# A decoder layer on one core: the convolution of the attention stage regrouped in PSUM and reordered

**Profile.** The page is one execution under the profiler, slowest core; times in us unless marked ns, Lnnn a source line. Parts: engine busy times, 40 slices in busy tenths (PEclk is TensorE's granted clock), DMA queues, the critical chain, the costliest instruction groups (busy, mean ns, idle before and its releaser), DMA issues.

```text
span 2328.3 us, 30928 instructions
## 1 busy us (share of the span) xinstructions
PE 2209.8 (95%) x11244; PEld 1075.5 (46%) x11244; DVE 1473.4 (63%) x2437; ACT 822.6 (35%) x1233; POOL 381.0 (16%) x245
## 2 busy tenths in 40 slices
PE   6887888888999999999999999999999999999998
PEld 3454444444544444444444444444444444444443
DVE  7887999999355364472836547283654756666663
ACT  3442333332133253352524335252433432333321
POOL 4667654663000000000000000000000021111110
PEclk9998989989899999999999999999999999999999
DMA  7432433441220000000101000010000210010010
GB/s 259 135 116 97 154 109 117 157 164 52 103 72 5 19 1 1 23 15 1 38 1 37 1 21 18 1 37 1 37 1 24 86 41 37 36 36 36 36 38 36
DMA packets 70333, 127.73 MB, mean 55 GB/s; under 512 B 5190, under 2 KB 30284, under 8 KB 69196
## 3 DMA queue, kind: packets, MB, share of 16 engines
q1 hardware_dynamic: 67772, 113.63, 13.9%
q0 software_dynamic: 1152, 8.39, 1.0%
q10 hardware_dynamic: 1296, 4.20, 0.4%
HBM read 88.39 MB, written 37.81 MB: 54 GB/s over the span
## 4 chain that ended last, share of the span: by engine, by line
PE 75%; DVE 9%; issue 5%; ACT 1%; DMA 0%; DVEq 0%; SPq 0%; ACTq 0%
PE bank L160 17%; PE bank L161 17%; PE bank L162 17%; PE bank L1888 9%; PE bank L1874 9%; DVE arena L1237 2%; DVE arena L1219 2%; PE bank L1678 1%; DVE arena L1242 1%; DVE arena L1264 1%; DVE arena L1198 1%; DVE arena L1194 1%; DVE arena L1272 1%; ACT arena L930 1%; PE bank L234 1%
## 5 line engine op out<-in xcount | busy, mean ns | idle before, releaser
L160 PE MATMUL bank<-arena 128*128 128x512 f16 (+1 forms) x2456 | 902.5, 373 | 52.6 <-DVE arena L1219 45.0
L161 PE MATMUL bank<-arena 128*128 128x512 f16 (+1 forms) x2456 | 901.9, 372 | 0.0
L162 PE MATMUL bank<-arena 128*128 128x512 f16 (+1 forms) x2456 | 899.4, 371 | 0.0
L160 PEld LDWEIGHTS bank<-arena 128*128 128x128 f16 x2456 | 240.5, 99 | 329.9 <-DVE arena L1219 50.6
L162 PEld LDWEIGHTS bank<-arena 128*128 128x128 f16 x2456 | 239.5, 99 | 281.6 <-issue 14.2
L161 PEld LDWEIGHTS bank<-arena 128*128 128x128 f16 x2456 | 239.5, 99 | 269.0 <-issue 13.2
L1394 DVE TENSOR_TENSOR arena<-arena 128x512 f32<-128x512 f32 x184 | 127.4, 692 | 349.6 <-ACT arena L1002 349.6
L833 POOL TENSOR_TENSOR arena<-arena 128x512 f32<-128x512 f32 x32 | 48.7, 1549 | 1634.2 <-DMA arena<-b 1313.3
L1002 ACT ACTIVATE arena<-bank,key_bias 128x512 f32<-128x512 f32 x200 | 137.4, 687 | 402.5 <-PE bank L162 402.5
L1874 PE MATMUL bank<-arena 128*128 128x512 f16 x1024 | 239.1, 379 | 0.0
L1888 PE MATMUL bank<-arena 128*128 128x512 f16 x1024 | 238.0, 379 | 0.0
(11 more groups left out here) (176 smaller groups left out, 1952.5 us busy)
## 6 DMA issues: line engine op xcount, KB each, us to landing
arena<-x SPq DMA_DIRECT2D x32, 1024.0 KB, 7.0
x<-arena SPq DMA_DIRECT2D x16, 1024.0 KB, 4.3
arena<-ffn_w POOLq DMA_DIRECT2D x8, 1024.0 KB, 5.2
out<-arena SPq DMA_DIRECT2D x8, 1024.0 KB, 4.3
arena<-ctxT SPq DMA_DIRECT2D x6, 1024.0 KB, 5.1
arena<-xT_hi SPq DMA_DIRECT2D x8, 514.0 KB, 8.4
arena<-xT_lo SPq DMA_DIRECT2D x8, 514.0 KB, 9.5
arena<-cos SPq DMA_DIRECT2D x8, 512.0 KB, 3.9
```

Of the source, the lines that this page charges most:

```text
L160: pe.matmul(out, w[0], x[0], start=first, stop=False)
L161: pe.matmul(out, w[0], x[1], start=False, stop=False)
L162: return pe.matmul(out, w[1], x[0], start=False, stop=last)
```

**Starting point.**

| | before |
|---|---|
| profiled execution | 2329.95 us |
| span of its core | 2328.3 us |
| TensorE busy | 2209.8 us (95%) |
| VectorE busy | 1473.4 us (63%) |
| ScalarE busy | 822.6 us (35%) |
| GpSimd busy | 381.0 us (16%) |

**Task.**

```python
x = x + attn(layernorm(x))           # 4096 x 512: the part that the change touches
x = x + cross_attn(ctx, layernorm(x))
x = x + ffn(layernorm(x))            # binarized weights

def attn(x):                         # c = 512, h = 8 heads, d = 64
    q, k = split(x @ qk_w + qk_b)
    q, k = elu(q) + 1, elu(k) + 1
    z  = 1 / (q . mean(k) + 1e-6)
    kv = einsum('nd,ne->de', rope(k), x) / sqrt(n)      # per head
    out = (rope(q) @ kv) * z
    lepe = conv1d(x, lepe_w, taps=3, padding='SAME') + lepe_b
    return out + lepe
```

**Change tried.** Stage b: the eight convolution tiles use four banks. Tiles 4 to 7 accumulate on top of tiles 0 to 3 after those were gathered, so each gather adds to one tile. The bias row enters by a matmul with a selector of ones in two rows. VectorE makes all transforms and all rope products; GpSimd keeps only the loads of the feed-forward weights. The queries, elu, rope and the first two transforms of block n+1 are worked within block n. The query bias has a semaphore of its own, so that work on queries doesn't wait for the bias row.

Stage a: ScalarE also copies each transposed bank in 32 bits (`full`) into a ring of two buffers, which are stored to a new tensor `xT_full`; stage b loads that in place of adding the two halves. The transposes of the next block wait for these copies.

```diff
-        CONV_BANKS = (4, 5, 7, 4, 5, 7, 4, 5)
+        CONV_BANKS = (4, 5, 6, 7, 4, 5, 6, 7)
...
             def store_xT(n, u):
+                store_full(n, 0)
+                store_full(n, 1)
                 sp.wait_ge(A.lo, HEAD + 4 * n + 4)
                 for k in range(2):
                     sp.dma_start(xT_v[k][:, :, bass.ds(n * T + EDGE, T)], a_xT[u][k]).then_inc(a_store[u], 16)
+                store_full(n, 2)
+                store_full(n, 3)
...
+            def load_full(n):
+                sp.dma_start(b_x32, xT_full_v[:, :, bass.ds(n * T + EDGE_FULL - 1, HALO)]).then_inc(b_full_load, 16)
...
-            def add_xT(n):
-                pool.wait_ge(b_xT_load, 32 * n + 32)
...
-                    transform(n, 2)
-                    pool.wait_ge(b_load[u], 48 * i + 48)
-                    for t in range(SUB):
-                        nc.gpsimd.tensor_tensor(b_x[u][:, t, :], b_x[u][:, t, :], b_lrow, ALU.add).then_inc(b_xb, 1)
...
-                    nc.gpsimd.tensor_tensor(b_oc, b_q[:, 2:4, :], b_cos[u], ALU.mult)
-                    nc.gpsimd.tensor_tensor(b_es, b_q[:, 0:2, :], b_sin[u], ALU.mult).then_inc(b_mpool, 1)
-                    transform(n, 3)
-                    if not (last and u):
-                        add_xT(n + 1)
...
+            def full(n, j):
+                act.wait_ge(a_fstore[j % 2], HEAD + 16 * (2 * n + j // 2))
+                act.wait_ge(A.lo, HEAD + 4 * n + j + 1)
+                nc.scalar.activation(a_full_ring[j % 2], bank[4 + j][:, :], ACT.Copy).then_inc(a_full, 1)
...
                     if more:
+                        full(n + 1, 0)
+                        full(n + 1, 1)
+                    if more:
                         act_a(n + 1, 0)
+                        full(n + 1, 2)
                         act_a(n + 1, 1)
+                        full(n + 1, 3)
...
+                    transform(n, 2)
+                    transform(n, 3)
+                    v_lo(n, 2)
+                    gather(i, n, u, 0)
                     v_lo(n, 3)
+                    gather(i, n, u, 1)
...
+                    heads_out(n, u, 0)
+                    if more:
+                        elu_b(n + 1, 0)
+                        elu_b(n + 1, 1)
+                        transform(n + 1, 0)
+                    heads_out(n, u, 1)
+                    if more:
+                        transform(n + 1, 1)
+                        elu_b(n + 1, 2)
+                        v_lo(n + 1, 0)
+                        elu_b(n + 1, 3)
+                        v_lo(n + 1, 1)
+                        turn_even(n + 1)
+                    gather(i, n, u, 4)
+                    if more:
+                        turn_odd(n + 1)
+                    gather(i, n, u, 5)
+                    if more:
+                        rope_even(n + 1)
+                    gather(i, n, u, 6)
+                    if more:
+                        rope_odd(n + 1)
+                    gather(i, n, u, 7)
+                    if more:
+                        q_lo(n + 1)
...
                     k_tile(n, u, 2)
                     if more:
+                        pe_block.wait_ge(a_full, HEAD + 4 * n + 4)
                         A.tensor_turn(pe_block, n + 1, 1 - u)
...
+                pe_block.wait_ge(b_mev, HEAD + 8 * n + k - 3)
                 if k % 2 == 0:
                     pe_block.wait_ge(b_vlo, HEAD + 4 * n + k // 2 + 1)
+                out = bank[CONV_BANKS[k]][:, :]
+                if k < 2:
+                    pe.matmul(out, b_sel, b_l16[1], start=True, stop=False)
...
+                    for k in range(4):
+                        conv(n, k)
                     pe_block.wait_ge(b_qlo, HEAD + n + 1)
...
+                    att(n, 0)
+                    att(n, 1)
+                    if more:
+                        q_tile(n + 1, 0)
+                        pe_block.wait_ge(b_zstep, HEAD + 2 * n + 1)
+                        q_tile(n + 1, 1)
                     att(n, 2)
                     att(n, 3)
+                    if more:
+                        q_tile(n + 1, 2)
+                        q_tile(n + 1, 3)
+                    for k in range(4, 8):
+                        conv(n, k)
```

More of the change, by code:

```diff
@@ L49 @@
 EDGE = 16
+EDGE_FULL = 8
 EPS = 1e-5
@@ L313, in build @@
         a_edge = sem("a_edge", None)
+        a_full = sem("a_full", "act")
+        a_fstore = [sem(f"a_fstore{k}", "sp") for k in range(2)]
         a_kps = sem("a_kps", "pe")
@@ L334, in build @@
         b_mix = Carve(top.at).f32(2, C)
+        a_full_ring = [Carve(top.at + 2 * C + k * T).f32(T) for k in range(2)]
+        assert top.at + 2 * C + 2 * T <= ARENA
         b_V = [None] * 4
@@ L351, in build @@
         d2, d3 = even[:, :, 1:PAIRS + 1], odd[:, :, 1:PAIRS + 1]
-        b_cos = [b.f32(2, T) for _ in range(2)]
-        b_sin = [b.f32(2, T) for _ in range(2)]
+        b_cos = b.f32(2, T)
+        b_sin = b.f32(2, T)
+        b_sel = b.f16(P)
+        b_l16 = (b.f16(C), b.f16(C))
         b_exp = [b.f32(T) for _ in range(2)]
@@ L602, in _, with store_full @@
                                  zeros16[:, 0:CT * EDGE].rearrange("p (j o) -> p j o", j=CT)).then_inc(a_edge, 16)
+            for col in (0, EDGE_FULL + N):
+                sp.dma_start(xT_full_v[:, :, col:col + EDGE_FULL],
+                             zeros16[:, 0:2 * CT * EDGE_FULL].bitcast(F32).rearrange("p (j o) -> p j o", j=CT)).then_inc(a_edge, 16)
+            def store_full(n, j):
+                sp.wait_ge(a_full, HEAD + 4 * n + j + 1)
+                sp.dma_start(xT_full_v[:, j, bass.ds(n * T + EDGE_FULL, T)], a_full_ring[j % 2]).then_inc(a_fstore[j % 2], 16)
             def store_xT(n, u):
+                store_full(n, 0)
+                store_full(n, 1)
                 sp.wait_ge(A.lo, HEAD + 4 * n + 4)
@@ L644, in _ @@
             after_a(sp)
-            sp.dma_start(b_bq, d["bq_rope"]).then_inc(b_lowload, 16)
+            sp.dma_start(b_bq, d["bq_rope"]).then_inc(b_bqload, 16)
             sp.dma_start(b_lrow, row_of("lepe_b")).then_inc(b_lowload, 16)
+            load_full(0)
+            load_tabs(0)
             load_b(0, 0)
+            sp.wait_ge(b_qps, HEAD + 4)
+            load_xT(1)
+            sp.wait_ge(b_rope, HEAD + 2)
+            load_tabs(1)
             def body_b(i, last):
@@ L875, in _ @@
             act_a(0, 0)
+            full(0, 2)
             act_a(0, 1)
+            full(0, 3)
             def body_a(i, last):
@@ L896, in body_a, with act_b, q_hi @@
                     if more:
+                        full(n + 1, 0)
+                        full(n + 1, 1)
+                    if more:
                         act_a(n + 1, 0)
+                        full(n + 1, 2)
                         act_a(n + 1, 1)
+                        full(n + 1, 3)
             pair_loop(body_a)
             after_a(act)
-            act.wait_ge(b_lowload, 32)
+            act.wait_ge(b_bqload, 16)
             def v_hi(n, k):
[L907 to L910, removed]
+                act.wait_ge(b_vd, HEAD + 4 * n + k + 1)
                 act.wait_ge(b_mps, HEAD + 8 * n + 2 * k - 6)
                 nc.scalar.activation(b_V[k][0], b_v32[k % 2], ACT.Copy).then_inc(b_vhi, 1)
+            def act_b(n, t):
+                act.wait_ge(b_qps, HEAD + 4 * n + t + 1)
+                act.wait_ge(b_qdone, HEAD + 4 * n + t - 1)
+                nc.scalar.activation(b_exp[t % 2], bank[t % 2][:, :], ACT.Exp, bias=b_bq[:, t:t + 1], scale=1 / WS)
+                nc.scalar.activation(b_relu[t % 2], bank[t % 2][:, :], ACT.Relu, bias=b_bq[:, t:t + 1],
+                                     scale=1 / WS).then_inc(b_acts, 1)
+            def q_hi(n):
+                act.wait_ge(b_qdone, HEAD + 4 * n + 4)
+                act.wait_ge(b_rope, HEAD + 2 * n + 2)
+                nc.scalar.activation(b_q16[0], b_q, ACT.Copy).then_inc(b_qhi, 1)
+            act_b(0, 0)
+            act_b(0, 1)
+            act.wait_ge(b_lowload, 16)
+            nc.scalar.activation(b_l16[0], b_lrow, ACT.Copy, scale=WS).then_inc(b_lhi, 1)
+            act_b(0, 2)
             v_hi(0, 0)
+            act_b(0, 3)
             v_hi(0, 1)
+            q_hi(0)
             def body_b(i, last):
@@ L919, in body_b @@
                     n = 2 * i + u
[L920 to L930, removed]
+                    more = not (last and u)
+                    v_hi(n, 2)
+                    v_hi(n, 3)
                     act.wait_ge(f_store, HEAD + 16 * n)
@@ L936, in body_b @@
                     act.dma_start(d["signs"][bass.ds(n, 1)].rearrange("g p n -> (g p) n"), f_signs).then_inc(f_store, 16)
-                    v_hi(n, 3)
-                    if not (last and u):
+                    if more:
+                        act_b(n + 1, 0)
+                        act_b(n + 1, 1)
                         v_hi(n + 1, 0)
+                        act_b(n + 1, 2)
                         v_hi(n + 1, 1)
+                        act_b(n + 1, 3)
+                    if more:
```

(173 more changed lines are left out.)

68 lines of the change are left out of this document (35 added, 33 removed).

**Effect.** Run time went down by 0.57%.

The changed kernel took 2319.49 us, median of 7 runs (2312.58 to 2321.43); the kernel before, on the same chips, 2330.9 us, median of 7 (2327.96 to 2335.47). The ratio is 0.9943, 95% interval 0.9928 to 0.9958: about 11 us or 0.6% faster.

What follows compares the result with a forecast made beforehand. The prediction took TensorE, about 36.6 us a block, to become the query stage's bound; eight blocks save 32 us, the key stage costs 10 us, net 22 us less: 2312 us, range 2290 to 2340.

Steps and rivals of the forecast that it cites:

- The fourth bank: Query and convolution stage: a fourth convolution bank frees TensorE from waiting on gathers; no separate size given.
- VectorE's sum: Query and convolution stage: VectorE's work a block, 40.6 - 2.7 - 9.1 + 4.9 = 33.7 us.
- The reading behind the sum: Query stage: same-shape products take 1.23 and 3.37 us because GpSimd multiplies during the second; 1.22 us undisturbed for 1024 columns.
- TensorE as the bound, with few stalls: Query and convolution stage: TensorE's work, about 36.6 us a block, becomes the bound, with 1.4 us of stalls.
- A mis-sized term: Query and convolution stage before the change: one block was taken as 42 us long.
- The 38 us predicted for a block: Query and convolution stage after the change: TensorE's work of about 36.6 us plus 1.4 us of stalls.
- the 4 us saved per block: Query and convolution stage: a block falls from 42 us to 38 us.
- Eight times 4 us: Query and convolution stage: eight blocks save 4 us each, 32 us in all.
- The key stage: Stage before the queries: extra ScalarE copies and stores, with waits on a two-buffer ring, cost 1.2 us a block, 10 us.

**Why the prediction was right in its direction and half right in its size.**

**The main cause.** The kernel got faster because GpSimd's arithmetic no longer runs beside VectorE in the query and convolution stage. VectorE was full there: 42.8 us of work in a 44.25 us block; after the change it was 33.4 us in about 40 us. Putting unrelated products, for whose results nothing waits, on GpSimd in the changed kernel raised VectorE's work to 43.9 us and the time from 2319.5 to 2372.4 us. Cutting GpSimd's arithmetic in the kernel before to a few columns (the rest of it left out), with its old order and banks, took the time from 2329.6 to 2259.5 us. With its transforms and rope products made by VectorE, still in the old order, the time was 2283.6 us. Neither the fourth bank nor the new order is needed for the gain.

**The fourth bank.** The forecast had it free TensorE from waiting on gathers. Before, that wait was 5.6 us a block (us in total, times, longest):

```profile
PE bank L160 <- DVE arena L1219: 45.0, 8, 5.9
```

With GpSimd's arithmetic cut and the three old banks kept, these matmuls didn't wait for a gather at all; with transforms and rope products on VectorE in the old order they waited 1.4 us a block. So it was mostly VectorE's lateness that made them wait, and the bank isn't needed to end most of it.

**VectorE's sum came out right, in part by chance.** The forecast had VectorE's work fall to 33.7 us a block; 33.4 us were measured. It started from 40.6 us, 2.2 us below the 42.8 us of a whole block, and it left out two more stretched operations, the query's low part and the second rope sum, which gave back 1.8 us a block. The first two lines are from before, the last two from after:

```profile
L1250 DVE TENSOR_TENSOR arena<-arena 128x2048 f16<-128x2048 f32 x8 | 29.1, 3642 | 6.5 <-ACT arena L930 6.5
L1247 DVE TENSOR_TENSOR arena<-arena 128x1024 f32<-128x1024 f32 x8 | 13.6, 1696 | 0.0
...
L1273 DVE TENSOR_TENSOR arena<-arena 128x2048 f16<-128x2048 f32 x8 | 18.3, 2293 | 11.7 <-ACT arena L949 11.7
L1269 DVE TENSOR_TENSOR arena<-arena 128x1024 f32<-128x1024 f32 x8 | 9.7, 1212 | 0.0
```

The two errors nearly cancelled. The reading behind the sum, that two products of one shape at 1.23 and 3.37 us differ by what GpSimd does at that moment, was confirmed: all such operations now take 1.22 us. The Trainium skill's page "SBUF — State Buffer", section "SBUF: two separate sides", says that VectorE and GpSimd share a pair of ports as an exclusive lock, which a VectorE operation with two inputs from that memory needs for its whole length when the GpSimd operation reads from it too. The traces agree: in the run with unrelated products on GpSimd, two elus (two such inputs) took 4.68 us under those products and the next one 0.68 us behind them, while two products with one operand in PSUM took 1.27 us under them, no longer than without GpSimd.

**The step that failed: TensorE as the bound, with few stalls.** The forecast had TensorE's own work set the time of a block, with 1.4 us of stalls beside it. In the changed kernel a block was set by a loop through memory. The store of a block's output took 9.5 us; SyncE waited for it before the next input load, and the load of the next block's 32-bit tokens, 10.0 us, stood behind that wait; then came some 18 us of VectorE's list and 2 us of issuing loads, and then the next store. With the short gaps between them that is 40.5 us. With the token load issued ahead of that wait, and in the last step ahead of the weight loads for the next stage too, the block took 37.5 us, of which TensorE was busy for 36.8 us, and the kernel 2297.4 us. So 22 us of the gain were held back by the place of one load in SyncE's list: 14 us in the first six steps from block to block and 8 us in the last. The waits of TensorE showed up far from it, at the attention's denominator, which VectorE makes late: 15.9 us in 7 waits, and 7.5 us in 7 with the load moved.

**A mis-sized term that hid this.** The forecast took a stretch of 42 us for one block; between first gathers it is 44.25 us. The 38 us predicted for a block was 40 us (six blocks took 240.3 us). Both were off by about 2 us, so the 4 us saved per block came out right, by chance. Eight times 4 us was still too much. Only seven block-to-block steps exist, and the first gather came 3.8 us later after the end of stage a than before (30.7 against 26.9 us). The last step took 45.3 us: 2 MB of weights for the next stage were issued ahead of the token load there, which landed after 14.7 us instead of 10.0 us.

**The key stage: the right sign, 4 us too much, and another reason.** The forecast allowed 1.2 us a block, 10 us in all, for waits on the ring's stores and for the transposes that wait for the copies. The stage got 6.3 us longer, 0.8 us a block, and ScalarE waited for a store of the ring only once, for 2.9 us. The reason was that two copies stood on ScalarE ahead of the exponential that VectorE waits for. With the copies behind it VectorE began the next stage at 221.7 us, as before the change, instead of 228.0 us. The time went from 2319.5 to 2314.4 us, a difference that isn't clear of the noise.

**Not foreseen.** Everything behind the convolution stage, whose instructions the change hardly touches, took 4.1 us longer. Cross attention's loop has two stops on TensorE that the profile puts down to nothing it shows:

```profile
1101.56 0.39 PE L164 MATMUL bank<-arena 128*128 128x512 f16 x1 [1.86 <-issue]
...
1377.87 0.39 PE L164 MATMUL bank<-arena 128*128 128x512 f16 x1 [2.26 <-issue]
```

They stand 276 us apart. They are in the changed kernel and in its three variants (3.7 to 4.5 us in all), and in neither the kernel before nor its two variants. In the changed kernel they come to 4.1 us; what makes them stays open.

The account in the two traces, by the end of the key stage (221.4 and 227.6 us) and of the last convolution (580.5 and 566.3 us): key stage +6.3, convolution stage 359.1 - 338.7 = -20.4, the rest +4.1, together -10.0 of the 10.1 us between the spans. Against the forecast (-32 + 10 = -22) the convolution stage fell short by 12 us, and the rest by 4 us; the key stage gave 4 us back.

**What to carry to other kernels.**

Before giving GpSimd a share of VectorE's elementwise work, compare one shape with and without GpSimd active: here 25 us of work a block on GpSimd stretched VectorE's own work from 32.0 to 42.8 us, and with the waits that this gave TensorE its granted clock was 0.92 instead of 1.00. When a load is moved off an engine and into a DMA queue, put it in the issuing engine's list where its own condition is met, ahead of waits that belong to other transfers; the chain of waits shows such a link as a store followed directly by a load. And a period is measured between two occurrences of the same instruction, not taken from a stretch that looks like a block.

**What the runs showed of the hardware that was not expected.**

A short stop of TensorE can cost more than itself. In the changed kernel a 3.04 us wait was followed by matmuls that start 0.43 us apart, where they had been 0.22 us apart, until 352.5 us (order of time on TensorE):

```profile
341.55 0.38 PE L164 MATMUL bank<-arena 128*128 128x512 f16 x1
341.77 0.38 PE L165 MATMUL bank<-arena 128*128 128x512 f16 x1
345.19 0.61 PE L163 MATMUL bank<-arena 128*128 128x512 f16 x1 [3.04 <-DVE arena L1337]
345.59 0.63 PE L164 MATMUL bank<-arena 128*128 128x512 f16 x1
346.02 0.63 PE L165 MATMUL bank<-arena 128*128 128x512 f16 x1
...
350.29 2.37 PE L1717 MATMUL bank<-arena 128*128 128x128 f32 x16
352.50 0.38 PE L163 MATMUL bank<-arena 128*128 128x512 f16 x1
```

The twelve matmuls between took 0.21 us each too long, some 2.5 us on top of the stop. The Trainium skill's page "TensorE: Matmul & The Clock Gate", section "Wait — 56ns, not 53.3ns?", gives 426.7 and 215.7 ns from start to start for 512 columns at the 1.2 and 2.4 GHz levels; the trace agrees, with 0.43 and 0.22 us. Not every such stop had this effect. Of four stops of 2.9 to 3.6 us at the same line, three were followed by seven or more matmuls 0.43 us apart; behind the one of 3.06 us that ended at 505.8 us they stayed 0.22 us apart, as they did behind the stops of 0.7 to 1.7 us. The block of the 3.04 us stop had a granted clock of 0.92, the one before it, whose wait for the denominator was 0.69 us, 1.00. In the kernel before, each of the three blocks from 292 to 425 us had a stop of 5.6 us followed by matmuls 0.43 us apart, and stood at 0.92; with the token load moved forward, or without GpSimd's arithmetic, the steady blocks stood at 1.00.
